# First graph's mask and rounded x on ScalarE, its ELU sum on GpSimd, and a new order of the first and last steps

**Profile.** The page is one execution under the profiler, slowest core; times in us unless marked ns, Lnnn a source line. Parts: engine busy times, 40 slices in busy tenths (PEclk is TensorE's granted clock), DMA queues, the critical chain, the costliest instruction groups (busy, mean ns, idle before and its releaser), DMA issues.

```text
span 338.1 us, 7382 instructions
## 1 busy us (share of the span) xinstructions
PE 318.5 (94%) x2418; PEld 301.3 (89%) x2418; DVE 287.0 (85%) x1013; ACT 293.3 (87%) x610; POOL 210.3 (62%) x238
## 2 busy tenths in 40 slices
PE   6778899999989999999999999999999999999992
PEld 3577799989889999999999999999999998998881
DVE  2889999999788989989898989989898989856635
ACT  1589989999699999999999999999999999993561
POOL 4340493877447666675967676676958676665623
PEclk9979999999999999999999999999999999999998
DMA  8633461560715455264464454363464462210122
GB/s 237 201 88 104 123 186 25 166 186 8 240 37 156 124 151 163 71 181 124 126 181 130 127 157 156 81 186 111 138 174 128 131 177 67 65 62 0 44 73 74
DMA packets 33494, 41.93 MB, mean 124 GB/s; under 512 B 1168, under 2 KB 25264, under 8 KB 33456
## 3 DMA queue, kind: packets, MB, share of 16 engines
q0 software_dynamic: 16416, 24.64, 26.6%
q1 hardware_dynamic: 16944, 16.78, 15.9%
q10 hardware_dynamic: 96, 0.03, 0.0%
HBM read 33.06 MB, written 8.39 MB: 123 GB/s over the span
## 4 chain that ended last, share of the span: by engine, by line
PE 79%; DVE 10%; POOL 4%; issue 3%; ACT 2%; DMA 1%; POOLq 0%; ACTq 0%; DVEq 0%
PE ps_l L1208 14%; PE ps_l L1168 9%; PE ps_l L1169 8%; PE ps_h L1138 8%; PE ps_h L1139 7%; PE ps_h L1140 7%; PE ps_probT L1122 6%; PE ps_l L1194 4%; PE ps_l L1196 4%; PE ps_l L1195 4%; PE ps_l L1180 4%; PE ps_f L1111 2%; DVE score L453 1%; DVE product L432 1%; DMA wfc<-w_fc 1%
## 5 line engine op out<-in xcount | busy, mean ns | idle before, releaser
L1138 PE MATMUL ps_h<-x_hi,probT_hi 128*128 128x256 f32 x256 | 78.8, 308 | 7.6 <-POOL x_lo L263 2.3
L1139 PE MATMUL ps_h<-x_lo,probT_hi 128*128 128x256 f32 x256 | 72.0, 281 | 0.0
L1140 PE MATMUL ps_h<-x_hi,probT_lo 128*128 128x256 f32 x256 | 72.0, 281 | 0.0
L1168 PE MATMUL ps_l<-xn_hi,adj_sb 128*128 128x256 f32 x256 | 64.0, 289 | 0.8 <-POOL xn_lo L304 0.5
L1208 PE MATMUL ps_l<-w_sb,xnT 128*128 128x256 f32 x256 | 62.5, 380 | 0.8 <-ACT w_sb L873 0.6
L1169 PE MATMUL ps_l<-xn_lo,adj_sb 128*128 128x256 f32 x256 | 62.5, 283 | 0.0
L304 POOL TENSOR_TENSOR xn_lo<-xn,xn_hi 128x1024 fp32r<-128x1024 f32 x15 | 36.0, 2400 | 38.6 <-ACT xn_hi L843 38.6
L1138 PEld LDWEIGHTS ps_h<-x_hi,probT_hi 128*128 128x128 f32 x256 | 48.6, 190 | 12.1 <-DVE probT_lo L484 9.0
L798 ACT ACTIVATE score<-score,f 128x512 f32<-128x512 f32 x64 | 44.4, 726 | 8.7 <-DVE row_max L453 8.6
L1168 PEld LDWEIGHTS ps_l<-xn_hi,adj_sb 128*128 128x128 f32 x256 | 48.8, 191 | 2.4 <-DVE y L560 0.9
L1208 PEld LDWEIGHTS ps_l<-w_sb,xnT 128*128 128x128 f32 x256 | 45.1, 189 | 6.5 <-issue 1.9
(11 more groups left out here) (78 smaller groups left out, 794.9 us busy)
## 6 DMA issues: line engine op xcount, KB each, us to landing
adj_sb<-adj POOLq DMA_DIRECT2D x15, 1024.0 KB, 5.9
x_sb<-x SPq DMA_DIRECT2D x16, 512.0 KB, 4.7
x_hi<-x POOLq DMA_DIRECT2D x15, 512.0 KB, 4.1
out<-o_sb SPq DMA_DIRECT2D x15, 512.0 KB, 3.2
adj_sb<-adj POOLq DMA_DIRECT2D x4, 256.0 KB, 4.6
out<-o_sb SPq DMA_DIRECT2D x4, 128.0 KB, 1.7
wfc<-w_fc ACTq DMA_DIRECT2D x1, 32.0 KB, 3.8
attn_cols<-w_attn ACTq DMA_DIRECT2D x1, 0.2 KB, 2.9
```

Source lines behind the costliest of these rows:

```text
L1138: nc.tensor.matmul(ps, probT_hi[:, c, blk], x_hi[n][:, k, :], start=(k == 0), stop=False)
L1139: nc.tensor.matmul(ps, probT_hi[:, c, blk], x_lo[n][:, k, :], start=False, stop=False)
L1140: last = nc.tensor.matmul(ps, probT_lo[:, c, blk], x_hi[n][:, k, :], start=False, stop=(k == NC - 1))
L1168: nc.tensor.matmul(ps, a, xn_hi[n][:, k, :], start=(k == 0), stop=False)
```

**Starting point.**

| | before |
|---|---|
| time, median of 3 runs | 339.91 us (339.04 to 342.74) |
| profiled execution | 339.95 us |
| span of the core in it | 338.1 us |
| busy: TensorE matmul | 318.5 us (94%) |
| busy: VectorE | 287.0 us (85%) |
| busy: ScalarE | 293.3 us (87%) |
| busy: GpSimd | 210.3 us (62%) |
| DMA | 41.93 MB, mean 124 GB/s |
| chain that ended last | TensorE 79%, VectorE 10%, GpSimd 4%, issue 3%, ScalarE 2%, DMA 1% |

**Reference program.**

```python
# per graph: x (512, 256), adj (512, 512) int32; W_fc (32, 256), W_attn (1, 64)
h = x @ W_fc.T
f1, f2 = h @ a1, h @ a2
scores = leaky_relu(f1[:, None] + f2[None, :], 0.2)
attn = softmax(where(adj == 0, -1e9, scores), axis=-1)
x = layernorm(x + elu(attn @ x))
xn = x / sqrt(max(sum(x * x, -1), 1e-12))
out = layernorm(x + ((xn @ xn.T) @ adj.astype(float32)) @ x)
```

**Change tried.** The mask of the first graph, in four parts, and the rounding of its x move from VectorE to ScalarE, which now has them at the head of its list. The sum that makes y of the first graph moves from VectorE to GpSimd. wfc is loaded by the sync engine's queue ahead of the first x, where it stood second in ScalarE's queue. GpSimd requests the second graph's adjacency behind three of the four x_lo parts. TensorE has 8 warm-up matmuls where it had 14 ahead of the first broadcast, and 28 where it had 24 behind it. The order of steps is new for graphs 0 to 3 on all engines, and in places for the last graphs; the loop is unchanged. The diff is cut: left out are further moves of the same kind in the lists of GpSimd (graphs 2 and 3), VectorE (graphs 2 and 3, and the last four), ScalarE (graphs 2 to 4) and TensorE (graphs 1 and 2).

```diff
@@ -207,6 +207,8 @@
                 sp.wait_ge(o_ok, g + 1)
                 sp.dma_start(out_rows[g], o_sb[:]).then_inc(out_stored, 16)
 
+            sp.dma_start(wfc[:], w_fc).then_inc(wfc_in, 16)
+
             load_x(0)
             load_x(1)
             load_x(2)
...
@@ -263,6 +265,10 @@
                 pool.tensor_tensor(x_lo[0][:, c, :], x_sb[0][:, c, :], x_hi[0][:, c, :].bitcast(F32),
                                    ALU.subtract).then_inc(x_lo_ok, 1)
 
+            def residual_sum_part(c):
+                pool.wait_ge(q_ok, c + 1)
+                pool.tensor_tensor(y[0][:, c, :], y[0][:, c, :], exp_h[:, c, :], ALU.add).then_inc(y_ok, 1)
+
             def residual_sum(g):
                 if not graph(g):
                     return
...
@@ -339,17 +345,22 @@
                 pool.wait_ge(scale2_ok, g + 1)
                 pool.tensor_tensor(bias2[n][:], scale2[n][:], neg_mean2[n][:], ALU.mult).then_inc(norm2_ok, 1)
 
-            load_adj(1)
             split_x_part(0)
             split_x_part(1)
             split_x_part(2)
+            load_adj(1)
             load_x_hi(1)
             split_x_part(3)
             split_x(1)
             load_adj(2)
+            residual_sum_part(0)
+            residual_sum_part(1)
+            load_x_hi(2)
+            residual_sum_part(2)
+            residual_sum_part(3)
+            load_x_hi(3)
             shifted_moments(0)
             power(0)
-            load_x_hi(2)
             norm(0)
             residual_sum(1)
             load_adj(3)
...
@@ -396,8 +406,8 @@
             shifted_moments(B - 1)
             power(B - 1)
             shifted_moments2(B - 3)
+            power2(B - 3)
             norm(B - 1)
-            power2(B - 3)
             shift2(B - 3)
             split_xn(B - 1)
             shifted_moments2(B - 2)
...
@@ -410,10 +420,6 @@
         @block.vector
         def _(dve):
             nc.vector.memset(warm[:], 1.0).then_inc(warm_in, 1)
-
-            def split_x_hi():
-                dve.wait_ge(x_in[0], 16)
-                nc.vector.tensor_copy(x_hi[0][:], x_sb[0][:]).then_inc(x_hi0_ok, 1)
 
             def copy_v(k):
                 dve.wait_ge(ps_v_ok, 2 - k)
...
@@ -434,11 +440,6 @@
                         scalar=0.0, op0=ALU.mult, op1=ALU.add, accum_out=f[n][:, k, c:c + 1])
                 last.then_inc(f2_ok if k else f1_ok, 1)
 
-            def make_mask_part(c):
-                dve.wait_ge(adj0_in[c], 16)
-                nc.vector.tensor_scalar(mask[:, c, :], adj_sb[0][:, c, :].bitcast(F32), -1.0, MASKED, ALU.add,
-                                        ALU.mult).then_inc(mask_ok, 1)
-
             def masked_f2(g, c):
                 if not graph(g):
                     return
...
@@ -496,8 +497,6 @@
                 dve.wait_ge(elu_ok, c + 1)
                 nc.vector.scalar_tensor_tensor(out=exp_h[:, c, :], in0=exp_h[:, c, :], scalar=1.0, in1=x_sb[0][:, c, :],
                                                op0=ALU.min, op1=ALU.add).then_inc(q_ok, 1)
-                dve.wait_ge(q_ok, c + 1)
-                nc.vector.tensor_tensor(y[0][:, c, :], y[0][:, c, :], exp_h[:, c, :], ALU.add).then_inc(y_ok, 1)
 
             def row_moments_part(c):
                 dve.wait_ge(y_ok, c + 1)
...
@@ -594,50 +593,46 @@
                     last = nc.vector.bn_aggr(mv2[n][:, c, :], stats2[:, c, :])
                 last.then_inc(mv2_ok, 1)
 
-            make_mask_part(0)
             copy_v(1)
             copy_v(0)
             node_scores(0, 1)
-            make_mask_part(1)
             node_scores(0, 0)
             masked_f2(0, 0)
             masked_f2(0, 1)
-            make_mask_part(2)
+            masked_f2(0, 2)
+            masked_f2(0, 3)
             negate_max(0, 0)
-            split_x_hi()
-            make_mask_part(3)
-            masked_f2(0, 2)
-            probT_lo_part(0, 0)
-            masked_f2(0, 3)
-            probT_lo_part(0, 1)
             negate_max(0, 1)
             node_scores(1, 1)
+            probT_lo_part(0, 0)
+            probT_lo_part(0, 1)
             node_scores(1, 0)
+            denominators(0)
+            probT_lo_part(0, 2)
             masked_f2(1, 0)
             masked_f2(1, 1)
             masked_f2(1, 2)
+            probT_lo_part(0, 3)
             masked_f2(1, 3)
-            denominators(0)
-            probT_lo_part(0, 2)
             negate_max(1, 0)
+            negate_max(1, 1)
+            node_scores(2, 0)
             node_scores(2, 1)
             residual_part(0)
-            probT_lo_part(0, 3)
-            negate_max(1, 1)
             residual_part(1)
-            residual_part(2)
-            row_moments_part(0)
-            row_moments_part(1)
             probT_lo_part(1, 0)
             probT_lo_part(1, 1)
+            row_moments_part(0)
+            residual_part(2)
             residual_part(3)
             denominators(1)
+            row_moments_part(1)
             row_moments_part(2)
             row_moments_part(3)
-            node_scores(2, 0)
-            masked_f2(2, 0)
             probT_lo_part(1, 2)
             probT_lo_part(1, 3)
+            masked_f2(2, 0)
+            masked_f2(2, 1)
             normalise_part(0)
             normalise_part(1)
             normalise_part(2)
...
@@ -774,9 +768,17 @@
         @block.scalar
         def _(act):
             act.dma_start(attn_cols[:], w_attn).then_inc(wfc_in, 16)
-            act.dma_start(wfc[:], w_fc).then_inc(wfc_in, 16)
             act.wait_ge(warm_in, 1)
             nc.scalar.activation(warm_exp[:], warm[:, 0:1], ACT.Exp)
+
+            def split_x_hi():
+                act.wait_ge(x_in[0], 16)
+                nc.scalar.activation(x_hi[0][:], x_sb[0][:], ACT.Copy).then_inc(x_hi0_ok, 1)
+
+            def make_mask_part(c):
+                act.wait_ge(adj0_in[c], 16)
+                nc.scalar.activation(mask[:, c, :], adj_sb[0][:, c, :].bitcast(F32), ACT.Copy, bias=-MASKED,
+                                     scale=MASKED).then_inc(mask_ok, 1)
 
             def make_mask(g):
                 if not graph(g):
...
@@ -892,43 +894,47 @@
                                                 bias=bias2[n][:, c:c + 1], scale=scale2[n][:, c:c + 1])
                 last.then_inc(o_ok, 1)
 
+            make_mask_part(0)
+            make_mask_part(1)
+            split_x_hi()
+            make_mask_part(2)
             lrelu(0, 0)
+            make_mask_part(3)
             lrelu(0, 1)
+            lrelu(0, 2)
+            lrelu(0, 3)
             softmax_exp(0, 0)
             softmax_exp(0, 1)
             probT_hi_part(0, 0)
+            softmax_exp(0, 2)
             probT_hi_part(0, 1)
-            lrelu(0, 2)
-            lrelu(0, 3)
-            make_mask(1)
-            softmax_exp(0, 2)
             softmax_exp(0, 3)
             probT_hi_part(0, 2)
+            make_mask(1)
+            elu_exp(0, 0)
+            elu_relu(0, 0)
+            elu_exp(0, 1)
             probT_hi_part(0, 3)
             lrelu(1, 0)
             lrelu(1, 1)
-            elu_exp(0, 0)
-            elu_relu(0, 0)
-            elu_exp(0, 1)
+            lrelu(1, 2)
+            lrelu(1, 3)
             elu_relu(0, 1)
-            lrelu(1, 2)
             softmax_exp(1, 0)
             elu_exp(0, 2)
-            lrelu(1, 3)
-            elu_relu(0, 2)
-            probT_hi_part(1, 0)
             softmax_exp(1, 1)
             softmax_exp(1, 2)
+            probT_hi_part(1, 0)
             probT_hi_part(1, 1)
+            elu_relu(0, 2)
             elu_exp(0, 3)
             elu_relu(0, 3)
             softmax_exp(1, 3)
+            probT_hi_part(1, 2)
+            probT_hi_part(1, 3)
             make_mask(2)
             elu_exp(1, 0)
             elu_relu(1, 0)
-            probT_hi_part(1, 2)
-            probT_hi_part(1, 3)
-            lrelu(2, 0)
             elu_exp(1, 1)
             elu_relu(1, 1)
             xn_hi_first(0)
...
@@ -939,60 +945,61 @@
             elu_relu(1, 2)
             elu_exp(1, 3)
             elu_relu(1, 3)
+            lrelu(2, 0)
+            scale_z(0, 0)
             lrelu(2, 1)
-            scale_z(0, 0)
             softmax_exp(2, 0)
-            softmax_exp(2, 1)
             scale_z(0, 1)
             scale_z(0, 2)
             scale_z(0, 3)
+            softmax_exp(2, 1)
+            copy_xnT(0, 0)
+            lrelu(2, 2)
             probT_hi_part(2, 0)
-            copy_xnT(0, 0)
-            probT_hi_part(2, 1)
-            lrelu(2, 2)
-            lrelu(2, 3)
+            copy_xnT(0, 1)
             softmax_exp(2, 2)
-            softmax_exp(2, 3)
-            copy_xnT(0, 1)
             copy_w(0, 0)
             copy_w(0, 1)
+            lrelu(2, 3)
+            probT_hi_part(2, 1)
             probT_hi_part(2, 2)
-            probT_hi_part(2, 3)
+            softmax_exp(2, 3)
+            xn_hi_part(1)
             elu_exp(2, 0)
             elu_relu(2, 0)
+            make_mask(3)
             elu_exp(2, 1)
+            probT_hi_part(2, 3)
```

(136 more changed lines are left out.)

**After the run.** Faster: a run takes 0.7% less time than it did.

| | before | after |
|---|---|---|
| time, median of 20 runs | 339.84 us (338.97 to 342.74) | 338.49 us (335.85 to 340.80) |
| ratio, with its 95% interval | | 0.993 (0.9906 to 0.9955) |
| profiled execution | 339.95 us | 337.06 us |
| span in it | 338.1 us | 334.2 us |
| mean granted clock in it | 0.99 | 0.999 |

The kernel is 0.7% faster by the ratio, about 2.4 us; the medians differ by 1.35 us, as both kernels scatter by some microseconds. The profiled execution shows more, 3.9 us of span, and this difference is the second half of the story.

A forecast was written before the change was run, and what follows sets the result against it. TensorE bounds from 40 us; ScalarE and VectorE set the pace before. ScalarE's run starting 1.3 us earlier, minus 0.5 for a mask part, plus 0.7 and 1.0, gives 2.5; a guessed 0.8 makes 3.3: 336.6 us, range 334.2 to 340.0.

The forecast's parts named there:

- That the limit before 40 us is the start, and the loop is not touched: From 40 us TensorE is the limit and the sixteen-graph loop is untouched; what can be won lies before 40 us.
- wfc 0.5 us earlier: At the start, wfc is issued at about 0.7 us instead of 1.21, bringing it in about 0.5 us earlier.
- 0.8 us for the mask parts and the warm-up matmuls on the way to the first scores: Mask parts of 0.34 us leave VectorE, six warm-up matmuls of 0.22 us leave the first broadcast's way: about 0.8 us.
- ScalarE's run starts earlier by that sum, and ScalarE sets the pace: Before 40 us, ScalarE and VectorE set the pace; ScalarE's run of work starts 1.3 us earlier.
- 1.0 us for closed idle time: About 1.0 us of ScalarE's idle time closes: x_lo is ready early, four sums of 0.42 us leave VectorE.
- 0.7 for a moved leaky ReLU: In ScalarE's run, its leaky ReLU of graph 2 goes behind xn_hi, worth 0.7 us.
- 0.8 us for the later reordering and the last steps: For the later reordering and the last steps, 0.8 us was added as a guess.
- the granted clock of 0.77 and 0.89: After TensorE's waits before attention matmuls, its clock falls to 0.77 and 0.89; matmuls of 15 to 25 us pay.
- The way to the other side, the later request for the second graph's adjacency: Requested some 6 us later, it stalls ScalarE's mask; the 3.3 us gain becomes about 1 us loss, time 341.

**Why the prediction was right in its direction and its range, and where it was wrong.**

**The outcome and its main cause.** The kernel went from 339.84 to 338.49 us (ratio 0.993), with 336.6 forecast, inside the range of 334.2 to 340.0. The largest chance, 0.48, was for a gain of over 1%; it came within 1%, which had 0.44. In the profiled executions the change is worth 3.9 us of span (338.1 to 334.2), all won before the first z matmul (39.6 to 35.6 us). The main cause is the early load of wfc, together with mask and rounding off VectorE: with wfc put back alone the span was 338.5 us; with mask and rounding put back alone, and the clock held full by filler matmuls, it was 337.6 us against 333.9; with wfc first alone, in the kernel before, 336.6.

So in span the early load gives 1.5 us by itself, and the other parts give 2.4 us behind it and nothing without it. How these 2.4 us divide over mask and rounding, the ELU sum and the new order is not shown: the new order was never taken out, and it makes the mask parts on VectorE dearer, as all four leaky ReLUs stand ahead of the first exponential (14.20 us with mask and rounding put back, 11.56 us with wfc first alone). In the timed runs of one chip wfc first alone took the median from 341.72 to 338.62 us (ratio 0.9913, 0.9887 to 0.9939) and the whole change took it to 337.13 (0.9872, 0.9821 to 0.9924); these intervals overlap.

The second cause takes part of the gain back. Between 20 and 30 us TensorE waits 4 of 10 us. A second profile shows its clock falling to half behind these waits, and the mean clock is lower in most executions, which are up to 4 us longer: 16 of 20 timed runs had spans of 334.9 to 338.3 us at a mean clock of 0.977 to 0.990, the other four 334.1 to 334.3 us at 0.998 or more. With the gaps filled by 41 matmuls that compute nothing the kernel took 335.73 us, and all four runs lay within 0.3 us.

**That the limit before 40 us is the start, and the loop is not touched: right.** The lead was 4.0 us at the first z matmul and 3.9 at the end.

**wfc 0.5 us earlier: wrong in size.** Its first matmul starts 2.0 us earlier (5.03 to 3.00). The forecast moved only the issue and kept the 3.78 us to landing. Issued ahead of x and most of the adjacency, the landing itself took 1.9 us. The load also changed its queue, and no run separates the queue from the place.

**0.8 us for the mask parts and the warm-up matmuls on the way to the first scores: right.** The first masked scores moved from 11.16 to 8.22 us, 2.9 us, and without wfc's 2.0 that leaves 0.9. The parts lean on each other: with wfc first alone the scores start at 9.60 us, as VectorE still stands at its first mask part, and with fewer warm-up matmuls as well but mask and rounding on VectorE at 9.48. So behind the early wfc nearly all comes from the mask parts (1.3 us) and little from the warm-up matmuls (0.1).

**ScalarE's run starts earlier by that sum, and ScalarE sets the pace: half right.** Its first leaky ReLU started 2.9 us earlier, but the first exponential only 1.2 (13.13 to 11.94) and the first attention matmul 1.8 (17.61 to 15.78), since all four leaky ReLUs and the last mask part now stand ahead of it. The forecast had 1.0 us for closed idle time and 0.7 for a moved leaky ReLU. TensorE's wait of 2.3 us for x_lo ended with the first attention matmul, so it is part of the 1.8. From there to the first z matmul, where the lead is 4.0 us, the traces show 2.2 more, and they lie on VectorE: it was busy 20.7 of these 22.0 us before and 18.8 of 19.8 after, and before, the chain of waits runs along it from 19.5 to 39.6 us, through three of the four ELU sums of 0.42 us:

```profile
28.32 0.42 DVE y L500
...
29.11 0.42 DVE y L500
...
32.16 0.42 DVE y L500
```

So the sums that left VectorE (1.7 us) are the likely larger part of the 2.2. That is read from two profiles; no run put the sums back alone.

**0.8 us for the later reordering and the last steps: wrong.** Behind 35.6 us they gave nothing; the lead shrank by 0.1 us from there to the end. The ELU sum takes 0.78 us a part on GpSimd where VectorE took 0.42.

**The clock: the step that failed.** The prediction read the granted clock of 0.77 and 0.89 as something that the matmuls of 15 to 25 us pay for, and gave it no term after the change. The waits did not vanish, they moved to 20 to 30 us, and the clock follows the waits. Of two executions of the same kernel, alike up to 22.9 us, the one that ran at half clock around 23 to 26 and 30 to 33 us ended 2.2 us later. That is why a span of 334.2 us at a full clock, 3.9 us below the profile before where 3.3 were forecast, goes with a median span of 336.6 us and a median time of 338.49. That the median lies inside the range owes something to luck: wfc gave four times its term, and the clock, which had none, took 2.4 us of span back at the median. The profile before is not at full clock either: TensorE ran at half clock there from 17.6 to 21.1 us. VectorE, on which the chain lies, was idle for 1.25 us between the first attention and the first z matmul, so I estimate that this cost the kernel before at most about 1.25 us of the 3.9. The kernel before with its gaps filled was not run, so how much of the gain fillers alone would bring there stays open.

The Trainium skill ("TensorE: Matmul & The Clock Gate", section "What's actually happening") says that the throttled state is the default and that activity releases it. The runs agree: filler matmuls that compute nothing held the mean clock at 0.994 to 0.999 in all four runs, where the kernel without them had 0.985 to 0.999, and took 1.4 us off the median on the same chip.

**The way to the other side, the later request for the second graph's adjacency: seen, and just missed.** The request moved from 4.57 to 10.29 us and is on the chain of waits: it landed at 16.53 us and the mask that needs it started at 16.55, 0.1 us after ScalarE was free, so nothing is left to spare. With the mask and rounding back on VectorE it became a wait of 1.09 us.

**What to carry to other kernels.**

A small load on which everything hangs belongs ahead of the large ones in time: here moving the issue by half a microsecond, ahead of the large ones, moved the first use by two. When a change moves TensorE's waits rather than removing them, add up what it does at half clock behind them, look at the span and clock of every run and not at one profile, and fill the gaps with matmuls that nobody waits for. Two parts of a change can each be worth nearly the whole gain when undone, so test them by undoing one and also by doing one.

**What the runs showed of the hardware that was not expected.**

VectorE's score product on two f32 tiles in SBUF (128x256) comes every 0.35 us alone and every 0.87 us beside a GpSimd subtraction of two f32 tiles in SBUF (128x256, 0.74 us); one product beside GpSimd's request for the adjacency took as long. With GpSimd held back until the products were through they were 0.35 us apart again. The masked score, whose second input is in PSUM, stayed at 0.68 us beside the same subtraction. The Trainium skill ("SBUF — State Buffer", section "Who interferes with whom") says that a VectorE instruction with two SBUF inputs contends with a GpSimd instruction that reads SBUF, and one with at most one SBUF input outside the two-port modes does not. For product and masked score beside the subtraction both cases come out as they did here.

TensorE's clock fell to half in one profiled execution whose longest wait was 2.0 us (20.9 to 22.9 us), and did not fall in another execution of the same kernel with the same wait. Which it would be was not to be seen from the instructions up to there; the spans of one unchanged kernel ran from 334.1 to 338.3 us.
